# Row one-hots of an expert-gate kernel written code-major, by eight one-source VectorE instructions

## The chip, the cores and the metric

The kernel runs on the 8 NeuronCores of one Trainium2 chip, each core on its own share of the tokens, with no exchange between cores. The metric is device time in microseconds (us) of the slowest core. Rows of a profile come from one profiled execution, from its slowest core, core 4.

## The reference

Two layers, each added to its input after a layer norm: a local attention over a window of five tokens, and a product-key expert layer, which is where the change lies. Per token and head (8 heads) it finds the 8 best of 64 keys in two halves, adds the two lists to 64 pairs, keeps the 8 best pairs, and uses their 64 expert numbers:

```python
scores, idx = jax.lax.top_k(sim, K)
all_scores = (scores[0][..., :, None] + scores[1][..., None, :]).reshape(b, s, NH, K * K)
all_idx = (idx[0][..., :, None] * NK + idx[1][..., None, :]).reshape(b, s, NH, K * K)
sc, pk = jax.lax.top_k(all_scores, K)
indices = jnp.take_along_axis(all_idx, pk, axis=-1)
wd = down[indices]
hmid = jnp.einsum('bnd,bnhkd->bnhk', inputs, wd)
hmid = jax.nn.sigmoid(sc) * jax.nn.gelu(hmid, approximate=False)
wu = up[indices]
return jnp.einsum('bnhk,bnhkd->bnd', hmid, wu)
```

## The kernel before

The kernel gathers no expert rows. It computes the hidden value of every token for all 4096 experts that can be reached, multiplies it by a dense gate that is zero for the experts not chosen, and multiplies by the whole `up` table. A core has 1024 tokens: 4 groups of 256, each worked on in 16 steps.

The dense gate of 8 tokens at a time (`PS` = 8) is a product of one-hots: an expert's number is split into a row code (0 to 127) and a column code (0 to 31, in one of two halves). For each token, `rows_hot` (slot by row code, fp16) is the stationary operand and `cols_gate` (slot by column code, times the gate, in two fp16 parts) the moving one; their product sums over the slots. So one step's `gates` is 8 tokens x 2 parts = 16 matmuls of 128x128 weights on 64 moving columns. Before the change a one-hot is laid out with the 8 tokens innermost: in `rows_hot` the 128 codes of one token stand 8 fp16 elements apart, and so do the 64 columns of `cols_gate`.

After the attention part come rounds `r` = -2 to 4 over `s_` = 0 to 15. In round `r` TensorE does, in this order in each step: `hidden` of group r+2 (12 matmuls, line 815), `gates` of group r+1 (line 827), `add_up` of group r (12 matmuls, line 797), and twice a round `choice_scores` (line 767). VectorE does in each step: `one_hots` of the next step (line 1294, waits until the gates of two steps earlier are done, since there are two buffers), `weigh` (line 1324: hidden values times the gates in PSUM), `first_parts` (line 1304: `cols_gate`), and one of eight pieces of the choice of experts for a later group (lines 1222 to 1279). ScalarE does the gelu and rounds the weighed values (`wgt_hi`, line 980); GpSimd (POOL) subtracts to get `wgt_lo` (line 609), and weighs the keys (line 600). Order on each engine is the order written; engines meet through semaphores. Rounds -1, 0, 1 and 2 have gates; only 0 and 1 have all three matmul sets; round 2 has neither `hidden` nor choices, round -1 no `add_up`. Round 3 is `add_up` alone.

At the start POOL writes the constant `iota_rows` (line 521) that `one_hots` compares with.

Of the kernel before, what the change touches and what calls it, by code (L numbers as in the profile page):

```python
# [19 lines left out]
def window_attention_peer_kernel(  # L20
# [20 lines left out]
    f16 = mybir.dt.float16  # L41
    f32r = mybir.dt.float32r
    ALU = mybir.AluOpType
    ACT = mybir.ActivationFunctionType
    AX = mybir.AxisListType

    P = 128
    STEPS, _, NB, H = x_tiles.shape
    S = out.shape[1]
    HC = H // P  # L50
# [20 lines left out]
    HK = NK // 2  # L71
    ST = 16
    CS, PS = CH // ST, P // ST
# [5 lines left out]
    with ctx:  # L79
        def sb(name, shape, dt=f32):  # L80
            return ctx.enter_context(nc.sbuf_tensor(name, shape, dt))

        def sem(name):
            return ctx.enter_context(nc.semaphore(name))
# [11 lines left out]
        ident = sb("ident", [P, P])  # L96
        counted_sb = sb("counted_sb", [P, STEPS])
        iota8 = sb("iota8", [P, K])
        iota_rows = sb("iota_rows", [P, P, PS], f16)
        iota_cols = sb("iota_cols", [P, 2 * HK, PS], f16)  # L100

        c_sb = sb("c_sb", [P, HC])
# [41 lines left out]
        codesT = [sb(f"codesT{i}", [P, 2, P // 2], f16) for i in range(2)]  # L144
        gateT = [sb(f"gateT{i}", [P, P // 2]) for i in range(2)]
        gate_parts = [sb(f"gate_parts{i}", [P, PARTS, P // 2], f16) for i in range(2)]

        rows_hot = [sb(f"rows_hot{i}", [P, P, PS], f16) for i in range(2)]
        cols_hot = [sb(f"cols_hot{i}", [P, 2 * HK, PS], f16) for i in range(2)]
        cols_gate = [sb(f"cols_gate{i}", [P, PARTS, 2 * HK, PS], f16) for i in range(2)]  # L150
        early = ExitStack()
# [78 lines left out]
        ps_gate = [bank[5], bank[6]]  # L230
# [94 lines left out]
        hits_ready = sem("hits_ready")  # L325
# [22 lines left out]
        def wait(eng, s, value):  # L348

            if value > 0:  # L350
                eng.wait_ge(s, value)
# [163 lines left out]
        def _(pool):  # L515
            g = nc.gpsimd
# [1 line left out]
            g.memset(band[:, :], 0.0).then_inc(const_step, 1)  # L518
            g.iota(iota8[:, :], [[1, K]], base=0, channel_multiplier=0,
                   allow_small_or_imprecise_dtypes=True).then_inc(const_step, 1)  # L520
            g.iota(iota_rows[:, :, :], [[1, P], [0, PS]], base=0, channel_multiplier=0,
                   allow_small_or_imprecise_dtypes=True).then_inc(const_step, 1)
            g.iota(iota_cols[0:P // 2, :, :], [[1, 2 * HK], [0, PS]], base=0, channel_multiplier=0,
                   allow_small_or_imprecise_dtypes=True).then_inc(const_step, 1)
# [5 lines left out]
                            base=0, pattern=[[-1, P]], channel_multiplier=1).then_inc(const_step, 1)  # L530
            g.affine_select(out=band[:, :], in_=band[:, :], compare_op=ALU.is_ge, fill=FAR,
                            base=W, pattern=[[-1, P]], channel_multiplier=1).then_inc(const_step, 1)
            pool.wait_ge(const_step, 8)
            g.affine_select(out=band[:, :], in_=band[:, :], compare_op=ALU.is_ge, fill=FAR,
                            base=W, pattern=[[1, P]], channel_multiplier=-1).then_inc(const_step, 1)
# [87 lines left out]
        def _(pe):  # L623
            mm = nc.tensor.matmul
# [194 lines left out]
            def gates(q):  # L819

                s_ = q % ST
                wait(pe, hits_ready, q + 1)
                wait(pe, first_ready, q + 1)
                wait(pe, gated, q - 1)
                for j in range(PS):
                    for m in range(PARTS):
                        last = mm(ps_gate[s_ % 2][:, j * 2 * HK:(j + 1) * 2 * HK], rows_hot[s_ % 2][:, :, j],  # L827
                                  cols_gate[s_ % 2][:, m, :, j], start=(m == 0), stop=(m == PARTS - 1))
                last.then_inc(gate_done, 1)

            def experts(half, par):
                r = 2 * half + par
                for s_ in range(ST):
                    u = s_ // TS
                    if is_group(r + 2) and s_ % TS == 0:
                        choice_scores(2 * (r + 2) + u)
                    if s_ == 0 and is_group(r - 1):
                        add_up(r - 1, ST - 1)
                    if is_group(r + 3) and s_ == INPUT_AT:
                        group_input(r + 3)  # L840
                    for d in hidden_at(r, s_):
                        hidden(d)
                    if is_group(r + 1):
                        gates(ST * (r + 1) + s_)
                    if s_ > 0 and is_group(r):
                        add_up(r, s_ - 1)
                    if is_group(r + 1) and s_ == CODES_AT[1]:
                        turn_codes(2 * (r + 1) + 1)
                    if is_group(r + 2) and s_ == CODES_AT[0]:
                        turn_codes(2 * (r + 2))  # L850
                    if r == GROUPS:
                        break
# [165 lines left out]
        def _(dve):  # L1018
            v = nc.vector
# [267 lines left out]
            def one_hots(q, n, s_):  # L1287

                u, j = s_ // TS, PS * (s_ % TS)
                if s_ % TS == 0:  # L1290
                    wait(dve, ct_read, n + 1)
                wait(dve, gate_done, q - 1)
                for hits, iota, a_ in ((rows_hot, iota_rows, 0), (cols_hot, iota_cols, 1)):
                    last = v.tensor_tensor(hits[s_ % 2][:, :, :], iota[:, :, :],  # L1294
                                           codesT[u][:, a_, j:j + PS].unsqueeze(1).broadcast_to(iota.shape), ALU.is_equal)
                last.then_inc(hits_ready, 1)
            def first_parts(q, n, s_):

                u, j = s_ // TS, PS * (s_ % TS)
                if s_ % TS == 0:  # L1300
                    wait(dve, split_step, n + 1)
                wait(dve, hits_ready, q + 1)
                shape = [P, PARTS, 2 * HK, PS]
                v.tensor_tensor(cols_gate[s_ % 2][:, :, :, :], cols_hot[s_ % 2][:, :, :].unsqueeze(1).broadcast_to(shape),  # L1304
                                gate_parts[u][:, :, j:j + PS].unsqueeze(2).broadcast_to(shape),
                                ALU.mult).then_inc(first_ready, 1)
# [20 lines left out]
            def experts(half, par):  # L1327
                r = 2 * half + par
                for s_ in range(ST):
                    u = s_ // TS  # L1330
                    if s_ == 1 and is_group(r - 1):
                        finish(r - 1, half if par else half - 1, 1 - par)
                    g, b = (r + 1, s_ + 1) if s_ < ST - 1 else (r + 2, 0)
                    if is_group(g):
                        one_hots(ST * g + b, 2 * g + b // TS, b)
                    q = ST * (r + 1) + s_ - 1
                    if 0 <= q < ST * GROUPS:
                        weigh(q)
                    if r == GROUPS - 1:
                        split_last(ST * r + s_, s_, r % 2)  # L1340
                    if is_group(g):
                        first_parts(ST * g + b, 2 * g + b // TS, b)
                    if is_group(r + 3) and s_ == INPUT_AT:
                        group_low(r + 3)
                    n = 2 * (r + 2) + u - (1 if s_ % TS < 2 else 0)
                    if (s_ >= 2 and is_group(r + 2)) or (s_ < 2 and is_group(r + 1)):
                        choices[(s_ - 2) % TS](n)
# [78 lines left out]
```

## Time and profile before

| what | us |
|---|---|
| median of 3 runs (681.99 to 689.71) | 682.18 |
| profiled execution, own time | 682.69 |
| its span on core 4 (other cores 677.4 to 680.1) | 680.9 |
| TensorE matmul busy | 593.7 (87%) |
| VectorE busy | 606.8 (89%) |
| ScalarE busy | 291.0 (43%) |
| GpSimd busy | 261.3 (38%) |
| TensorE on the chain that ended last | 44% of the span |
| VectorE on that chain | 10% of the span |

The span runs from the first to the last instruction; the time has 1.8 us more around it. Busy shares are means over stages that differ; matmuls overlap, so TensorE's busy time says little of its speed. The chain names what the last instruction was waiting for, step by step back. It stops short of the start, so its shares don't add up to 100%.

### The profile page before, as it was taken

The numbers are of one execution on the slowest core, as the hardware profiler recorded it, in microseconds if no ns is written. First come the engines' busy times: TensorE is split into PE (matmuls) and PEld (weight loads), VectorE is DVE, ScalarE is ACT, GpSimd is POOL, SyncE is SP. The second block draws the span as 40 slices with busy tenths as digits, with TensorE's granted clock in tenths as the row PEclk, the third lists the DMA queues.
The fourth block names the chain that finished last, engine by engine and source line by source line (L and its number), as shares of the span: only waits on it lengthen the run. The fifth ranks groups of instructions, "written<-read, shape, count | busy, mean of one in ns | idle before, by whom it ended". The sixth has DMA issues, their size and how long they took to land.

```text
span 680.9 us, 12591 instructions; the slowest of 8 cores (677.4 to 680.9 us)
## 1 busy us (share of the span) xinstructions
PE 593.7 (87%) x4216; PEld 549.9 (81%) x4216; DVE 606.8 (89%) x1920; ACT 291.0 (43%) x718; POOL 261.3 (38%) x212
## 2 busy tenths in 40 slices
PE   4797788787787888659689999999999999999997
PEld 3697688776686777658479897998989989999987
DVE  3499999999999999994999999998998988999943
ACT  2486676766666666523442122322323223221132
POOL 4115555555555554520740101343332433433300
PEclk9598979988989998959988898899999999979999
DMA  6035753233223212003643122333323333123253
GB/s 171 2 105 167 226 158 92 90 111 107 92 81 109 63 63 77 1 2 123 218 154 95 62 84 88 93 97 105 119 84 126 98 105 120 52 78 94 78 153 110
DMA packets 46672, 69.00 MB, mean 101 GB/s; under 512 B 5264, under 2 KB 21648, under 8 KB 46608
## 3 DMA queue, kind: packets, MB, share of 16 engines
q1 hardware_dynamic: 46608, 68.20, 32.4%
q8 instruction: 34, 0.56, 0.3%
q14 instruction: 30, 0.25, 0.1%
HBM read 56.64 MB, written 11.53 MB: 100 GB/s over the span
## 4 chain that ended last, share of the span: by engine, by line
PE 44%; DVE 10%; issue 1%; DMA 1%; ACT 0%; DVEq 0%; SPq 0%
PE bank L827 16%; PE bank L797 13%; PE bank L815 10%; PE bank L767 3%; DVE topi L1228 1%; DVE cols_gate L1304 1%; DVE rows_hot L1294 1%; PE bank L741 1%; DVE grid L1324 1%; DVE besti L1250 1%; DMA up_lo<-up_lo_scratch 1%; DVE cols_hot L1294 1%; DVE top L1222 1%; DVE hot L1258 1%; DVE hot L1266 0%
## 5 line engine op out<-in xcount | busy, mean ns | idle before, releaser
L827 PE MATMUL bank<-cols_gate,rows_hot 128*128 128x64 f16 x1024 | 136.7, 302 | 6.3 <-DVE cols_gate L1304 5.8
L827 PEld LDWEIGHTS bank<-cols_gate,rows_hot 128*128 128x128 f16 x1024 | 120.2, 146 | 11.5 <-issue 6.2
L609 POOL TENSOR_TENSOR wgt_lo<-grid,wgt_hi 128x512 fp32r<-128x512 f32 x48 | 70.5, 1470 | 127.4 <-ACT wgt_hi L980 127.4
L692 PE MATMUL bank<-ln_hi,wgt_lo 128*128 128x256 f32 x272 | 67.3, 330 | 41.0 <-DVE ln_lo L1131 40.8
L980 ACT ACTIVATE wgt_hi<-grid 128x512 fp32r<-128x512 f32 x64 | 40.6, 635 | 137.1 <-PE bank L797 115.5
L692 PEld LDWEIGHTS bank<-ln_hi,wgt_lo 128*128 128x128 f32 x272 | 52.1, 223 | 52.8 <-DVE ln_lo L1131 52.8
L567 POOL TENSOR_TENSOR hot<-hot,flat 128x512 f32<-128x512 f32 x31 | 39.7, 1279 | 112.7 <-DVE flat L1121 112.7
L815 PE MATMUL bank<-ln_hi,down_hi 128*128 128x256 f32 x256 | 80.8, 316 | 1.6 <-DMA down_lo<-down_lo_scratch 1.5
L960 ACT ACTIVATE grid<-bank 128x512 f32<-128x512 f32 x64 | 38.3, 601 | 98.8 <-PE bank L815 97.9
L797 PE MATMUL bank<-up_hi,wgt_hi 128*128 128x256 f32 x256 | 78.6, 307 | 1.4 <-DVE xres L1285 0.9
L815 PE MATMUL bank<-ln_lo,down_hi 128*128 128x256 f32 x256 | 76.3, 298 | 0.0
L815 PE MATMUL bank<-ln_hi,down_lo 128*128 128x256 f32 x256 | 76.1, 297 | 0.0
L797 PE MATMUL bank<-up_lo,wgt_hi 128*128 128x256 f32 x256 | 73.4, 287 | 0.0
L797 PE MATMUL bank<-up_hi,wgt_lo 128*128 128x256 f32 x256 | 73.2, 286 | 0.0
L1324 DVE TENSOR_TENSOR grid<-grid,bank 128x512 f32<-128x512 f32 x64 | 70.2, 1097 | 1.8 <-PE bank L827 1.8
L1294 DVE TENSOR_TENSOR rows_hot<-iota_rows,codesT 128x1024 f16<-128x1024 f16 x64 | 51.6, 806 | 12.6 <-PE bank L827 10.8
L707 PE MATMUL bank<-wgt_hi,ln_hi 128*128 128x258 f32 x272 | 58.6, 312 | 2.4 <-DVE flat L1180 2.4
L1304 DVE TENSOR_TENSOR cols_gate<-cols_hot,gate_parts 128x1024 f16<-128x1024 f16 x64 | 56.4, 881 | 0.1
L815 PEld LDWEIGHTS bank<-ln_hi,down_hi 128*128 128x128 f32 x256 | 53.1, 208 | 4.0 <-DMA down_lo<-down_lo_scratch 2.5
L815 PEld LDWEIGHTS bank<-ln_lo,down_hi 128*128 128x128 f32 x256 | 53.2, 208 | 1.2 <-issue 1.2
L908 ACT ACTIVATE flat<-flat,nbias,rstd 128x256 f32<-128x256 f32 x68 | 37.2, 596 | 39.7 <-DVE nbias L1109 39.6
L797 PEld LDWEIGHTS bank<-up_hi,wgt_hi 128*128 128x128 f32 x256 | 50.3, 196 | 3.4 <-DVE wgt_lo L1313 2.7
(143 smaller groups left out, 1516.6 us busy)
## 6 DMA issues: line engine op xcount, KB each, us to landing
down_lo<-down_lo_scratch SPq DMA_DIRECT2D x64, 256.0 KB, 2.9
up_lo<-up_lo_scratch SPq DMA_DIRECT2D x64, 256.0 KB, 2.7
flat<-x_tiles SPq DMA_DIRECT2D x34, 256.0 KB, 3.0
grid<-down_t SPq DMA_DIRECT2D x16, 256.0 KB, 4.5
down_lo_scratch<-down_lo SPq DMA_DIRECT2D x16, 256.0 KB, 3.7
grid<-up_c SPq DMA_DIRECT2D x16, 256.0 KB, 4.3
up_lo_scratch<-up_lo SPq DMA_DIRECT2D x16, 256.0 KB, 2.7
flat<-w_query SPq DMA_DIRECT2D x4, 512.0 KB, 9.2
```

Source lines behind the costliest of these rows:

```text
L567: g.tensor_tensor(acc_mid[:, 0, :], acc_mid[:, 0, :], l2, ALU.add).then_inc(stats_added, 1)
L609: g.tensor_tensor(wgt_lo[s_ % 2][:, :, :].rearrange(tokens, b=ST), grid[d // ST % 2][:, :, s_, :, :].rearrange("p b c t -> p c b t"), wgt_ ...
L692: last = mm(ps_g[:, m, :], w, x_, start=(t_ == 0), stop=(t_ == len(terms) - 1))
L707: last = mm(ps_v[b], x_, w, start=(t_ == 0), stop=(t_ == len(terms) - 1))
L797: last = mm(ps_y[:, u, :], w, t_, start=(s_ == 0 and m == 0), stop=(s_ == ST - 1 and m == len(terms) - 1))
L815: last = mm(ps_hid[s_ % 2][:, c * GT:(c + 1) * GT], w, x_, start=(m == 0), stop=(m == len(terms) - 1))
L827: last = mm(ps_gate[s_ % 2][:, j * 2 * HK:(j + 1) * 2 * HK], rows_hot[s_ % 2][:, :, j], cols_gate[s_ % 2][:, m, :, j], start=(m == 0), sto ...
L960: a(grid[d // ST % 2][:, :, d % ST, :, :].rearrange("p b c t -> p c b t"), ps_hid[d % 2][:, :].rearrange("p (c b t) -> p c b t", c=CS, b=S ...
L980: a(wgt_hi[s_ % 2][:, :, :].rearrange(tokens, b=ST), grid[r % 2][:, :, s_, :, :].rearrange("p b c t -> p c b t"), ACT.Copy).then_inc(wgt_r ...
L1294: last = v.tensor_tensor(hits[s_ % 2][:, :, :], iota[:, :, :], codesT[u][:, a_, j:j + PS].unsqueeze(1).broadcast_to(iota.shape), ALU.is_equal)
L1304: v.tensor_tensor(cols_gate[s_ % 2][:, :, :, :], cols_hot[s_ % 2][:, :, :].unsqueeze(1).broadcast_to(shape), gate_parts[u][:, :, j:j + PS] ...
L1324: v.tensor_tensor(block_, block_, ps_gate[b % 2][:, :].rearrange("p (t s c) -> p t s c", s=ST, c=CS), ALU.mult).then_inc(gated, 1)
```

## The change

The 8 tokens of a step and the 128 row codes change places in `rows_hot`, so that one token's 128 codes lie side by side. One comparison of 1024 elements, with the codes as a second tensor, becomes eight comparisons of 128 elements, each with the token's code as a per-partition scalar. `iota_rows` shrinks to 128 elements. `cols_hot` and `cols_gate` keep their layout.

```diff
-        iota_rows = sb("iota_rows", [P, P, PS], f16)
+        iota_rows = sb("iota_rows", [P, P], f16)
...
-        rows_hot = [sb(f"rows_hot{i}", [P, P, PS], f16) for i in range(2)]
+        rows_hot = [sb(f"rows_hot{i}", [P, PS, P], f16) for i in range(2)]
...
-            g.iota(iota_rows[:, :, :], [[1, P], [0, PS]], base=0, channel_multiplier=0,
+            g.iota(iota_rows[:, :], [[1, P]], base=0, channel_multiplier=0,
...
-                        last = mm(ps_gate[s_ % 2][:, j * 2 * HK:(j + 1) * 2 * HK], rows_hot[s_ % 2][:, :, j],
+                        last = mm(ps_gate[s_ % 2][:, j * 2 * HK:(j + 1) * 2 * HK], rows_hot[s_ % 2][:, j, :],
                                   cols_gate[s_ % 2][:, m, :, j], start=(m == 0), stop=(m == PARTS - 1))
...
-                for hits, iota, a_ in ((rows_hot, iota_rows, 0), (cols_hot, iota_cols, 1)):
-                    last = v.tensor_tensor(hits[s_ % 2][:, :, :], iota[:, :, :],
-                                           codesT[u][:, a_, j:j + PS].unsqueeze(1).broadcast_to(iota.shape), ALU.is_equal)
-                last.then_inc(hits_ready, 1)
+                for k in range(PS):
+                    v.tensor_scalar(rows_hot[s_ % 2][:, k, :], iota_rows[:, :], codesT[u][:, 0, j + k:j + k + 1], None, ALU.is_equal)
+                v.tensor_tensor(cols_hot[s_ % 2][:, :, :], iota_cols[:, :, :],
+                                codesT[u][:, 1, j:j + PS].unsqueeze(1).broadcast_to(iota_cols.shape),
+                                ALU.is_equal).then_inc(hits_ready, 1)
```

## Rows read from the trace of the kernel before

**Rows 1.** Windows, rounds -1 to 2: length, busy by engine, granted clock, DMA

```profile
351.00:424.00 73.00, 67.20 (x472) 61.46 (x472) 71.06 (x231) 13.19 (x34) 4.25 (x5) 0.91 0.29 92
424.00:505.00 81.00, 80.60 (x635) 77.86 (x634) 76.10 (x226) 23.73 (x51) 30.93 (x23) 0.98 0.32 102
505.00:590.00 85.00, 85.00 (x664) 80.48 (x664) 75.69 (x226) 22.47 (x48) 32.45 (x23) 1.00 0.31 100
590.00:646.00 56.00, 55.82 (x442) 54.73 (x440) 55.10 (x66) 10.96 (x22) 23.05 (x18) 0.94 0.27 81
```

**Rows 2.** Chain of waits, two pieces of round 0: start, length, what

```profile
444.80 1.99 PE bank L827 x16
...
448.22 1.43 PE bank L815 x12
```

**Rows 3.** Timeline of VectorE, one step of round 0: start, duration, what

```profile
443.98 0.67 DVE L1294 TENSOR_TENSOR rows_hot<-iota_rows,codesT 128x1024 f16<-128x1024 f16 x1
444.57 0.41 DVE L1294 TENSOR_TENSOR cols_hot<-iota_cols,codesT 128x512 f16<-128x512 f16 x1
...
448.81 0.67 DVE L1294 TENSOR_TENSOR rows_hot<-iota_rows,codesT 128x1024 f16<-128x1024 f16 x1
```

**Rows 4.** Groups of instructions: small VectorE operations, total us, mean ns

```profile
L1034 DVE TENSOR_SCALAR bs<-bs 128x2 uint32<-128x2 uint32 x1 | 0.2, 169 | 0.0
L1115 DVE TENSOR_SCALAR rstd<-rstd,counted_sb 128x2 f32<-128x2 f32 x34 | 7.5, 220 | 0.0
L1121 DVE TENSOR_SCALAR flat<-flat,mv,rstd 128x256 f32<-128x256 f32 x68 | 25.0, 410 | 1.4 <-DVE rstd L1115 0.2
L1180 DVE TENSOR_SCALAR flat<-flat,bqk_sb 128x128 f32<-128x128 f32 x1 | 0.3, 286 | 0.0
L1059 DVE TENSOR_TENSOR flat<-pair 128x256 f32<-128x256 f32 x1 | 0.4, 420 | 0.0
```

**Rows 5.** Timeline of VectorE: one-source instructions following each other without a wait

```profile
45.18 0.73 DVE L1121 TENSOR_SCALAR flat<-flat,mv,rstd 128x256 f32<-128x256 f32 x2
...
419.10 0.20 DVE L1252 TENSOR_SCALAR pos<-besti 128x64 uint32<-128x64 uint32 x1
419.21 0.19 DVE L1253 TENSOR_SCALAR pos<-besti 128x64 uint32<-128x64 uint32 x1
```

**Rows 6.** Windows, line 827 alone, two steps: length, PE, PEld, granted clock

```profile
356.75:358.70 1.95, 1.88 (x16) 1.88 (x16) 0.50 0.39 89
449.60:451.60 2.00, 2.00 (x16) 1.76 (x16) 1.00 0.65 242
```

**Rows 7.** Windows, line 815 alone, one step: the same columns

```profile
358.70:361.40 2.70, 2.67 (x12) 2.64 (x12) 0.50 0.43 149
```

**Rows 8.** Groups of instructions: the three fp16 operations, mean over 64

```profile
L1304 DVE TENSOR_TENSOR cols_gate<-cols_hot,gate_parts 128x1024 f16<-128x1024 f16 x64 | 56.4, 881 | 0.1
L1294 DVE TENSOR_TENSOR rows_hot<-iota_rows,codesT 128x1024 f16<-128x1024 f16 x64 | 51.6, 806 | 12.6 <-PE bank L827 10.8 <-DVE pos L1253 0.9
L1294 DVE TENSOR_TENSOR cols_hot<-iota_cols,codesT 128x512 f16<-128x512 f16 x64 | 38.8, 606 | 0.0
```

**Rows 9.** Lines 1294 and 1304 alone: duration ns min/median/max

```profile
L1294 DVE TENSOR_TENSOR rows_hot<-iota_rows,codesT x64: 661/684/1826, 350.9 to 641.9; 128x1024 f16<-128x1024 f16 x64
L1294 DVE TENSOR_TENSOR cols_hot<-iota_cols,codesT x64: 408/418/1547, 351.5 to 642.5; 128x512 f16<-128x512 f16 x64
L1304 DVE TENSOR_TENSOR cols_gate<-cols_hot,gate_parts x64: 670/694/1769, 352.1 to 643.9; 128x1024 f16<-128x1024 f16 x64
```

**Rows 10.** Timeline of POOL and VectorE, one step of round 2

```profile
619.72 1.28 POOL L609 TENSOR_TENSOR wgt_lo<-grid,wgt_hi 128x512 fp32r<-128x512 f32 x1 [2.09 <-ACT wgt_hi L980]
620.06 1.49 DVE L1304 TENSOR_TENSOR cols_gate<-cols_hot,gate_parts 128x1024 f16<-128x1024 f16 x1
```

**Rows 11.** Timeline of the start: POOL's constant, TensorE's first transposes

```profile
1.21 1.94 POOL L521 IOTA iota_rows<- 128x1024 f16 x1
...
10.89 0.58 PEld L665 LDWEIGHTS bank<-ident,flat 128*128 128x128 f32 x4
```

## The prediction

> **What bounds the kernel now.** The page's shares (VectorE 89% busy, TensorE 87%) can't tell which of the two sets the pace, so I cut the span by rounds and read the windows [rows 1]; the reader should set each busy time against the length of its window. In round -1 VectorE is busy 71.06 of 73.0 us: it sets the end there. In rounds 0 and 1 TensorE is busy 80.60 of 81.0 and all of 85.0 us, VectorE 76.10 and 75.69: TensorE sets the end, with VectorE only 4.9 and 9.3 us behind. In round 2 both are full, 55.82 and 55.10 of 56.0. The chain of waits shows what TensorE's 4.85 us per step consist of [rows 2]: gates 1.99 from 444.80, `hidden` 1.43 from 448.22, and the 1.43 between them `add_up`. VectorE starts its steps at the same distance, 443.98 to 448.81 us, 4.83 [rows 3]. So the two engines run nearly level through 295 us, and the change touches both: it may take time from TensorE's gates, and it puts instructions on VectorE. The question is what the lagging of the two becomes.
>
> **VectorE: what is removed.** One instruction per step, 64 in all. From its start to the start of `cols_hot` it takes 444.57 - 443.98 = 0.59 us [rows 3]; I use 0.60, since its median duration is 0.684 [rows 9] and some 0.08 of that overlaps the next instruction.
>
> **VectorE: what is added.** Eight one-source comparisons of 128 fp16 elements with a per-partition scalar. The trace has none of that shape, so I build its price. (a) A one-source instruction on 2 elements with no such scalar took 169 ns; with one, 220 [rows 4]: the scalar costs some 50 ns. (b) With one scalar and 128 fp32 elements it took 286 [rows 4], 66 ns more for 126 more elements, 0.52 ns each. (c) Two of 256 elements with two scalars each, with no wait between them, took 0.73 us together [rows 5]; one alone has 0.41 [rows 4], so the second starts 0.73 - 0.41 = 0.32 after the first, and only 0.09 is hidden under the next: the scalar's price is paid each time. (d) 16-bit data: two-source work on 512 fp16 elements has a median of 418 ns [rows 9], on 256 fp32 elements 420 [rows 4]; 16 bits halve the time per element there. If the same holds with one source, 128 elements cost 33 ns in place of 66: 286 - 33 = 253 ns, and 253 - 85 = 0.167 us from start to start.
>
> Bounds: with no gain from 16 bits, 286 - 85 = 0.20; with the data free, as on 2 elements, 220 - 85 = 0.135; with the scalar free as well, 0.11, as the pair of lines 1252 and 1253 has it (419.10 to 419.21, 64 elements, no such scalar [rows 5]). I take 0.167, as each of its parts is in a row. Eight make 1.34 us, 0.74 more per step than the instruction removed; 16 steps a round make 11.8 us, 64 steps 47 us. The ends give 8 x 0.11 - 0.60 = 0.28 per step (4.5 a round) and 8 x 0.20 - 0.60 = 1.0 (16 a round).
>
> A rule of the Trainium skill gives another price. By "VectorE: DVE Perf Modes", section "The TRN2 errata — SBUF-src ops pay a fixed extra latency per instruction", an SBUF instruction takes 58 cycles plus the elements over the mode's rate at 0.96 GHz; for 128 elements at four a cycle that is an estimate of 94 ns, eight in 0.75 us, 0.15 more per step than now. The sum by it would be near 685 us. The trace speaks against it here: the rows with a per-partition scalar lie higher on each of the two counts, duration and spacing.
>
> **TensorE: what is changed.** 16 matmuls a step load their 128 weights from neighbouring elements in place of elements 16 bytes apart; their 64 moving columns stay 16 bytes apart. The gates take 1.88 us of matmul time at granted clock 0.50 (1.2 GHz) and 2.00 at 1.00 (2.4 GHz) [rows 6], while the 12 matmuls of line 815 take 2.67 at the lower level [rows 7] and 1.43 in round 0, whose mean is 0.98 [rows 1, 2]. So the array's clock doesn't set the gates' 0.12 us apiece; something that doesn't follow that clock does, and the reads with a step are what they have and line 815 has not. Which of the two reads it is, the trace can't tell. Bounds: nothing gained, if the moving side sets it (line 815 also has 0.12 per pair with its weights side by side); down to 16 x 0.03 = 0.48 us a step if 64 columns go at the rate of 256 in 0.12. I see no reason for a loss: columns and instructions stay. I take the middle, some 1.1 to 1.3 us. It doesn't enter the sum, as the next part shows.
>
> **The sum, round by round.** VectorE's work, with 11.8 us added, against the window's length [rows 1]:
> - round -1: 71.06 + 11.8 = 82.9 against 73.0: +9.9
> - round 0: 76.10 + 11.8 = 87.9 against 81.0: +6.9
> - round 1: 75.69 + 11.8 = 87.5 against 85.0: +2.5
> - round 2: 55.10 + 11.8 = 66.9 against 56.0: +10.9
>
> Together +30.2 us. In every round VectorE now passes TensorE's busy time even with the gates as slow as now (80.6, 85.0, 55.8), so a faster gate series only turns into waiting; it is the cover that VectorE's 17 idle us give that is used up. 682.69 + 30.2 = 712.9 for the profiled execution; the median lies 0.5 lower: 712.4, rounded to 712.
>
> **What the sum takes as unchanged.** VectorE's busy time holds waiting. `wgt_lo` on POOL ran from 619.72 to 621.00, and `cols_gate`, started at 620.06, took 1.49 us in place of 0.69 [rows 10]: the two don't run together. Over all 64 steps, mean less median [rows 8, 9] is 0.122 for `rows_hot`, 0.188 for `cols_hot` and 0.187 for `cols_gate`, 31.8 us in all. `rows_hot` then takes part for 1.34 instead of 0.60 us of a step (the three together 2.3 instead of 1.55), which argues for up to half as much again, +16 us; eight short instructions and a new phase could also let POOL's work fall beside other instructions: half less, -16 us. I keep it as it is and put both in the range.
>
> **Queues and edits at nothing.** Behind the eight instructions on VectorE stand `cols_hot`, `weigh` and `cols_gate`; for the first and last TensorE's next gates wait, for `weigh` ScalarE's rounding in round 0 to 2 and the second next gates. All are moved back by 0.74, which is the sum above. No DMA is touched, and SP's queue isn't. `iota_rows` takes 1.94 us on POOL at the start and will take less; it ends at 3.15, POOL's other constants follow, and TensorE first uses one at 10.89 [rows 11], so up to 1.9 us less there is hidden by what TensorE does until then. A loss of that cover could give at most those 1.9 us back. Round 3 has no one-hots.
>
> **Rivals.**
> - *The scalar is cheap.* If short 16-bit comparisons follow at 0.11 us, 4.5 us a round are added: 75.6, 80.6, 80.2 and 59.6 against 73, 81, 85 and 56, from +1 (if TensorE's gates get faster and let rounds 0 and 1 shrink) to +6: 683 to 689. For it: lines 1252 and 1253, which have no scalar. Against: the instructions with one, all higher [rows 4, 5]. The rule of the Trainium skill above lies on its side.
> - *TensorE's gain comes through.* This is the faster end. It decides from the point where VectorE's step is no longer than TensorE's shortened one: price 0.11 and half of the waiting for POOL gone. Then +1 - 16 = -15 us, 667. For it: TensorE does set the end in rounds 0 and 1. Against: it needs two favourable prices at once. The Trainium skill ("Advanced Engine Details and Errata", section "SBUF Cachelines") has 16-byte lines and a penalty for each access that goes to another line, by which the weights' step of 16 bytes is the worst case and the gates would get faster; that the gates don't follow the array's clock agrees with it.
> - *The comparison isn't run fast.* Twice the 66 ns of (b): 286 + 66 - 85 = 0.27 a piece, 25 us a round: 96, 101, 101 and 80, +83: 765. Against: (b) and (c) agree on 0.52 ns an element (286 + 66 + 50 = 402, and 410 is there).
> - *The gates don't get faster at all.* Then the change has done only its VectorE half; VectorE's sum already passes TensorE's, so the time is the forecast's, 712.
>
> **How the numbers follow.** Forecast case, VectorE sets the pace at 0.135 to 0.20 a piece: chance 0.78, 712. Its own ends: 0.20 gives 87.1, 92.1, 91.7 and 71.1, +47, 729; 0.135 gives 7.7 us a round, 78.8, 83.8, 85 (TensorE's) and 62.8, +15.4, 697; the waiting for POOL moves 712 to 697 or 728. Taken together 692 to 742. Cheap scalar 0.13, faster 0.05, slow comparison 0.04. The range 690 to 740 leaves out most of the last three. About 2% (13.6 us, 696 upward) is what a measurement of this kernel can tell from no change: slower 0.80 (the forecast case but its lowest edge, and the slow comparison), within 2% 0.16, faster 0.04.
>
> **What would show it.** In the profile after: the eight comparisons start 0.16 to 0.20 us apart; windows of one round are 1 to 11 us longer with VectorE busy for all of them; TensorE's idle time before the gates is released by `cols_gate` of line 1304 or its successor in rounds 0 and 1 too; mean less median of `cols_hot` and `cols_gate` stays near 0.19. The gates' 1.99 us per step falls, or not, without effect. The prediction is wrong if the spacing is near 0.11, or if the waiting for POOL shrinks by more than the eight instructions cost; also if TensorE, idle between its series, is granted the lower clock often, at which `hidden` takes 2.67 in place of 1.43 [rows 2, 7]: that would make it slower still.

## The result and the profile after

The changed kernel takes 717.64 us (median of 10 runs, 716.14 to 722.21). The kernel before, run beside it, has a median of 688.46 (10 runs, 681.38 to 700.72), and the ratio is 1.048 with a 95% interval of 1.0435 to 1.0525. In some of the runs of before one half of the chip showed a lower clock; the ratio leaves those out, the median doesn't. The profiled execution took 716.69 us against 682.69, 34.0 more.

Windows of the rounds -1 to 2, cut at the first `rows_hot` of each; columns as in [rows 1]:

```profile
349.00:428.00 79.00, 66.04 (x452) 59.74 (x452) 77.34 (x335) 13.11 (x34) 3.14 (x4) 0.81 0.27 80
428.00:521.00 93.00, 88.52 (x649) 81.53 (x648) 91.11 (x340) 23.49 (x51) 27.90 (x22) 0.92 0.29 93
521.00:609.00 88.00, 84.47 (x663) 78.61 (x662) 86.54 (x337) 22.22 (x48) 30.33 (x22) 1.00 0.32 97
609.00:683.00 74.00, 61.92 (x469) 58.84 (x468) 72.33 (x184) 11.44 (x23) 23.60 (x19) 0.86 0.23 65
```

VectorE (the third busy time) now fills every window but for 1.5 to 1.9 us. TensorE, which had 80.60 of 81.0 and 85.0 of 85.0 in the middle two [rows 1], is idle for 4.5 and 3.5. Taken from the start of a round's first `rows_hot` to that of the next (the last to the end of its gates), the rounds compare so:

| round | before us | after us | added | forecast |
|---|---|---|---|---|
| -1 | 68.66 | 79.50 | +10.8 | +9.9 |
| 0 | 81.18 | 92.39 | +11.2 | +6.9 |
| 1 | 83.82 | 88.19 | +4.4 | +2.5 |
| 2 | 63.62 | 73.62 | +10.0 | +10.9 |
| sum | 297.28 | 333.70 | +36.4 | +30.2 |

The forecast's windows [rows 1] don't quite coincide with these rounds, so the additions are compared, not the lengths. Ahead of the rounds the execution after was 1.8 us shorter and behind them 0.6, which leaves the 34.0. The 1.8 can't be put down to the smaller `iota_rows`: the eight cores of before alone start their rounds at 348.8 to 350.9 us, those of after at 348.1 to 350.5.

The chain of waits of round 0, where [rows 2] had TensorE alone, goes from one VectorE instruction to the next, through both one-hots, `weigh` (`grid`) and `cols_gate`:

```profile
442.32 1.00 DVE grid L1325
443.32 1.30 DVE cols_gate L1305
...
446.65 1.30 DVE rows_hot L1294 x8
447.96 0.33 DVE cols_hot L1295
...
449.20 0.68 DVE cols_gate L1305
...
454.98 0.67 DVE cols_gate L1305
```

The page's shares of the chain, 44% TensorE and 10% VectorE before, have changed places. (The page is that of core 3, whose span is the same to 0.1 us; on core 6, whose rows stand here otherwise, the chain has 37% VectorE and 16% TensorE.)

```profile
DVE 44%; PE 9%; issue 4%; ACT 0%; DVEq 0%
```

The three fp16 operations alone, duration in ns as min/median/max, answer to [rows 9]:

```profile
L1294 DVE TENSOR_SCALAR rows_hot<-iota_rows,codesT x512: 225/248/1373, 349.1 to 678.5; 128x128 f16<-128x128 f16 x171
L1295 DVE TENSOR_TENSOR cols_hot<-iota_cols,codesT x64: 406/417/447, 350.4 to 678.7; 128x512 f16<-128x512 f16 x64
L1305 DVE TENSOR_TENSOR cols_gate<-cols_hot,gate_parts x64: 668/689/1406, 350.9 to 680.0; 128x1024 f16<-128x1024 f16 x64
```

and their groups with the total busy time and the mean, answering to [rows 8]:

```profile
L1294 DVE TENSOR_SCALAR rows_hot<-iota_rows,codesT 128x128 f16<-128x128 f16 x512 | 127.6, 324 | 2.0 <-PE bank L827 0.9 <-DVE pos L1253 0.2
...
L1305 DVE TENSOR_TENSOR cols_gate<-cols_hot,gate_parts 128x1024 f16<-128x1024 f16 x64 | 47.5, 742 | 0.1
...
L1295 DVE TENSOR_TENSOR cols_hot<-iota_cols,codesT 128x512 f16<-128x512 f16 x64 | 26.7, 418 | 0.0
```

The maximum of `cols_hot` fell from 1547 ns to 447: it never waits any more. `rows_hot` grew from 51.6 us to 127.6, and mean less median, which stands for waiting here as in the prediction, shows where it sits now: (324 - 248) x 512 = 38.9 us in the comparisons, (742 - 689) x 64 = 3.4 in `cols_gate`, together 42.4 with the 0.1 of `cols_hot`, where before had 31.8. The timeline has both kinds of step, and TensorE's gates of one step:

```profile
433.05 2.52 POOL L600 TENSOR_TENSOR hot<-hot,topf 128x512 f32<-128x512 f32 x2 [28.44 <-DVE hot L1258]
433.07 3.52 DVE L1294 TENSOR_SCALAR rows_hot<-iota_rows,codesT 128x128 f16<-128x128 f16 x8
...
446.57 1.39 DVE L1294 TENSOR_SCALAR rows_hot<-iota_rows,codesT 128x128 f16<-128x128 f16 x8
...
444.73 2.02 PE L827 MATMUL bank<-cols_gate,rows_hot 128*128 128x64 f16 x16 [1.23 <-DVE cols_gate L1305]
```

With no POOL instruction beside them, eight comparisons take 1.39 us; less one duration and divided by seven that is (1.39 - 0.248) / 7 = 0.163 us from start to start. With two POOL instructions beside them eight took 3.52. The timeline of that step, narrowed to the middle of the second POOL instruction, has a single comparison, which began with it and lasted to its end:

```profile
434.27 1.29 POOL L600 TENSOR_TENSOR hot<-hot,topf 128x512 f32<-128x512 f32 x1
434.29 1.33 DVE L1294 TENSOR_SCALAR rows_hot<-iota_rows,codesT 128x128 f16<-128x128 f16 x1
```

So it is throughout: 38 of the 512 comparisons take over 0.8 us, the others under 0.35, and each of the 38 ends 50 to 55 ns after a POOL instruction does, 26 after `wgt_lo` (line 609) and 12 after the weighing of keys (line 600).

The 16 gate matmuls took 2.02 us from first start to last end, where a step of before (from 444.64) took 2.15; by the start times of the records that is 0.115 us apiece in place of 0.123. Line 827 with what TensorE waited for ahead of it, us and times:

```profile
its engine sat idle before it (us, times) until:
...
  DVE cols_gate L1305: 28.8, 23
```

Most of these 28.8 us lie in rounds -1 and 2; by the waits of the two windows in the middle, rounds 0 and 1 have 2.5 each. There TensorE is not far behind VectorE.

### The profile page after: what moved, and what is told of

It is laid out like the page before. It is cut to its first block, busy times and chain, and to the rows that moved or that the text cites. A ratio compares the mean times of both kernels' runs of the same rounds, so it can differ in the third digit from the quotient of the medians.

```text
span 714.9 us, 13039 instructions; the slowest of 8 cores (709.7 to 714.9 us)
## 1 busy us (share of the span) xinstructions
PE 610.2 (85%) x4216; PEld 558.8 (78%) x4216; DVE 654.8 (92%) x2368; ACT 290.5 (41%) x718; POOL 252.2 (35%) x212
## 4 chain that ended last, share of the span: by engine, by line
DVE 44%; PE 9%; issue 4%; ACT 0%; DVEq 0%
DVE rows_hot L1294 16%; DVE cols_gate L1305 6%; DVE grid L1325 5%; PE bank L797 4%; DVE topi L1228 3%; DVE cols_hot L1295 3%; DVE top L1222 2%; PE bank L815 2%; PE bank L827 2%; DVE hot L1258 1%; DVE part L1274 1%; DVE besti L1250 1%; DVE best L1245 1%; PE bank L741 1%; DVE pair L1243 1%
## 5 line engine op out<-in xcount | busy, mean ns | idle before, releaser
L827 PE MATMUL bank<-cols_gate,rows_hot 128*128 128x64 f16 x1024 | 129.1, 294 | 26.4 <-DVE cols_gate L1305 25.4
L827 PEld LDWEIGHTS bank<-cols_gate,rows_hot 128*128 128x128 f16 x1024 | 111.6, 116 | 35.2 <-issue 30.2
L1294 DVE TENSOR_SCALAR rows_hot<-iota_rows,codesT 128x128 f16<-128x128 f16 x512 | 127.5, 322 | 2.0 <-PE bank L827 0.5
L692 PEld LDWEIGHTS bank<-ln_hi,wgt_lo 128*128 128x128 f32 x272 | 51.9, 222 | 51.6 <-DVE ln_lo L1131 51.5
L797 PE MATMUL bank<-up_hi,wgt_hi 128*128 128x256 f32 x256 | 82.0, 320 | 1.3 <-DVE xres L1285 0.9
L797 PE MATMUL bank<-up_hi,wgt_lo 128*128 128x256 f32 x256 | 76.6, 299 | 0.0
L815 PEld LDWEIGHTS bank<-ln_hi,down_hi 128*128 128x128 f32 x256 | 56.7, 222 | 4.2 <-DMA down_lo<-down_lo_scratch 2.4
L815 PEld LDWEIGHTS bank<-ln_lo,down_hi 128*128 128x128 f32 x256 | 56.6, 221 | 1.4 <-issue 1.4
L815 PEld LDWEIGHTS bank<-ln_hi,down_lo 128*128 128x128 f32 x256 | 56.4, 220 | 0.0
L797 PEld LDWEIGHTS bank<-up_hi,wgt_hi 128*128 128x128 f32 x256 | 53.7, 210 | 3.4 <-DVE wgt_lo L1314 2.5
L797 PEld LDWEIGHTS bank<-up_lo,wgt_hi 128*128 128x128 f32 x256 | 53.5, 209 | 0.2 <-issue 0.2
```

The source lines that it names most:

```text
L692: last = mm(ps_g[:, m, :], w, x_, start=(t_ == 0), stop=(t_ == len(terms) - 1))
L797: last = mm(ps_y[:, u, :], w, t_, start=(s_ == 0 and m == 0), stop=(s_ == ST - 1 and m == len(terms) - 1))
L815: last = mm(ps_hid[s_ % 2][:, c * GT:(c + 1) * GT], w, x_, start=(m == 0), stop=(m == len(terms) - 1))
L1294: v.tensor_scalar(rows_hot[s_ % 2][:, k, :], iota_rows[:, :], codesT[u][:, 0, j + k:j + k + 1], None, ALU.is_equal)
```

## Experiments

**Which side of the gate matmul sets its time.** Theory: the weights' 16-byte step costs, and the moving side's too. Rival: one of them is free. Of each edit only the part of a line that changes is shown, here and below.

`weights_side`, an edit to the kernel before:

```diff
-rows_hot[s_ % 2][:, :, j],
+rows_hot[s_ % 2][:, :, :].rearrange("p a b -> p (a b)")[:, j * P:(j + 1) * P],
```

> The kernel before, VectorE untouched; only TensorE's stationary operand is read from neighbouring elements (it gets the wrong codes, so the gates computed are not the reference's). It is the TensorE half of the change alone. My theory now (the moving operand, still read with a step of 16 bytes, sets the pace of the gates): spacing of the gate matmuls 0.115 us as in the changed kernel, against 0.123 before; 16 x 0.008 = 0.13 us a step, over the 32 steps of rounds 0 and 1 some 4 us: 676 to 682 us, a ratio of 0.99 to 1.0. Theory of the prediction (a middle gain of 0.7 to 0.9 us a step): spacing near 0.07 us and 20 us less, limited by VectorE to some 670.

`moving_side`, an edit to the kernel before:

```diff
-cols_gate[s_ % 2][:, m, :, j], start
+cols_gate[s_ % 2][:, m, :, :].rearrange("p a b -> p (a b)")[:, j * 2 * HK:(j + 1) * 2 * HK], start
```

> The kernel before, VectorE untouched; only TensorE's moving operand is read from neighbouring elements, the weights stay 16 bytes apart (the columns are mixed up, so the gates are not the reference's). If the moving side alone set the 0.123 us, the spacing falls far below 0.10. If both reads cost about the same and run side by side, the weights still hold it at 0.10 to 0.12 and the time stays at 676 to 682 us.

`both_side` has both edits, on the kernel before.

> The kernel before, VectorE untouched; both operands of the gate matmuls are read from neighbouring elements (contents mixed up, so the gates are not the reference's). My theory: only now the spacing falls, to 0.03 to 0.07 us, and the gates from 1.97 to some 0.5 to 1.1 us a step. The time then falls only as far as VectorE lets it: rounds 0 and 1 from 81 and 84 us to VectorE's own 76, round 2 and round -1 unchanged: 682 - 12 = 670. Rival (TensorE's share comes through in all rounds): 48 steps x 1 us = 635.

One step of round 0 from each, in the timeline: start, time from the first start to the last end, and the 16 matmuls. First `weights_side`:

```profile
448.23 2.02 PE L827 MATMUL bank<-cols_gate,rows_hot 128*128 128x64 f16 x16
```

then `moving_side`:

```profile
446.68 1.14 PE L827 MATMUL bank<-cols_gate,rows_hot 128*128 128x64 f16 x16 [1.25 <-issue]
```

then `both_side`:

```profile
445.98 0.71 PE L827 MATMUL bank<-cols_gate,rows_hot 128*128 128x64 f16 x16
```

By the start times of the records the matmuls follow each other at 0.115, 0.061 and 0.029 us. Neither side is free, but they don't add up: the slower one sets nearly all of the time, and it is the moving side. With the weights alone side by side, as in the change, the moving side's 0.115 stays, and 0.008 is gained. Of the two outcomes written down for `moving_side` the first came: it falls far below 0.10, and the weights' step holds it at 0.061. That the spacing would fall only with both edits, as expected of `both_side`, missed by that. `both_side` takes 0.029 at granted clock 1.00 and some 0.052 at 0.50, while the other two keep their 0.061 and 0.115 at either level: only without either step do the gates follow the array's clock.

The times: `weights_side` 688.23 (4 runs, 676.90 to 693.52), `moving_side` 670.98 (668.08 to 675.71), `both_side` 670.03 (669.14 to 670.74). None of the three has a ratio to before on record, and `weights_side` spread too widely to tell its 4 us from nothing. Why the second gain, of `moving_side` to `both_side`, is worth nothing shows in the windows of `both_side`: VectorE has the whole of every round but for 0.6 to 1.9 us.

```profile
350.00:418.00 68.00, 43.09 (x457) 36.78 (x456) 66.34 (x220) 13.12 (x34) 4.62 (x5) 0.90 0.32 101
418.00:498.00 80.00, 71.12 (x650) 65.43 (x649) 78.12 (x233) 23.48 (x51) 28.67 (x22) 0.80 0.35 103
498.00:576.00 78.00, 70.16 (x640) 63.45 (x638) 76.68 (x207) 21.84 (x47) 28.24 (x22) 0.81 0.38 109
576.00:632.00 56.00, 37.60 (x435) 34.76 (x435) 55.41 (x84) 10.66 (x23) 28.42 (x18) 0.89 0.26 77
```

**The two halves of the change apart.** `eight_stepped` is the changed kernel with the weights read 16 bytes apart as before, so it has VectorE's half alone:

```diff
-rows_hot[s_ % 2][:, j, :],
+rows_hot[s_ % 2][:, :, :].rearrange("p a b -> p (a b)").rearrange("p (c t) -> p c t", t=PS)[:, :, j],
```

> The changed kernel's eight VectorE instructions, but TensorE reads its weights 16 bytes apart as before (mixed up, so the gates are not the reference's). It is the VectorE half of the change alone. My theory: VectorE sets the pace in every round, so the time is the changed kernel's within 3 us, a ratio to before of 1.04 to 1.055. Rival (the faster weight reads gave back part of the loss): some 4 to 15 us more than the changed kernel, a ratio of 1.06 or over.

`eight_both_side` is the changed kernel with the moving edit of `moving_side` as well, so that TensorE gets the whole gain.

> The changed kernel, and TensorE's moving operand is read from neighbouring elements as well (columns mixed up, so the gates are not the reference's). My theory: the gate matmuls go at 0.03 us in place of 0.115, 1.4 us a step less on TensorE, and next to nothing comes of it, since VectorE with its eight comparisons sets the pace in every round: within 8 us of the changed kernel, and 45 us over the same reads with VectorE's one instruction (670). Rival (TensorE still holds part of rounds 0 to 2): 15 to 40 us less than the changed kernel.

`after_again` is the changed kernel once more, on the chip of the second of these.

> The changed kernel as it is, for the comparison on the same chip: 714 to 720 us, eight comparisons 0.163 us apart.

`eight_stepped` took 718.83 us (4 runs, 715.25 to 719.74), its median within the changed kernel's own range; the ratio that its expectation names is not on record. `eight_both_side` took 715.45 (ratio to before 1.0405, 1.0351 to 1.0459), `after_again` 718.27 (1.0426, 1.0405 to 1.0446). The gates' time can be 2.13, 2.02 or 0.71 us a step, and the kernel's stays the same within 3.4 us. One step of `eight_stepped` in the timeline:

```profile
445.13 2.13 PE L827 MATMUL bank<-cols_gate,rows_hot 128*128 128x64 f16 x16 [1.23 <-DVE cols_gate L1305]
```

and of `eight_both_side`:

```profile
449.24 0.71 PE L827 MATMUL bank<-cols_gate,rows_hot 128*128 128x64 f16 x16
```

So the whole loss is VectorE's half, and a faster gate series only turns into waiting, as the prediction had it.

**What a comparison costs.** `eight_constant` is the changed kernel with a number in the instruction in place of the per-partition scalar:

```diff
-codesT[u][:, 0, j + k:j + k + 1], None, ALU.is_equal)
+float(16 * k), None, ALU.is_equal)
```

> The changed kernel, but the eight comparisons take a constant in place of the token's code (so the gates are not the reference's): the per-partition scalar alone is removed. My theory: start to start 0.11 us in place of 0.163, 64 x 8 x 0.053 = 27 us less work on VectorE, which sets the pace in every round: 686 to 692 us. Rival (the number of instructions is the price, not the scalar): spacing stays above 0.15 and the time above 710 us.

`eight_wide` is the changed kernel with its source in fp32:

```diff
-iota_rows = sb("iota_rows", [P, P], f16)
+iota_rows = sb("iota_rows", [P, P])
```

> The changed kernel, but the constant that is compared with is fp32 in place of fp16; the result stays fp16. My theory (step (d) of the prediction: 16 bits halve the 0.52 ns an element): each comparison takes some 33 ns more, 0.196 us from start to start, 64 x 8 x 0.033 = 17 us more than the changed kernel. Rival (for 128 elements the data's width is lost in the fixed price): spacing stays at 0.163 and the time too.

A series of eight with no POOL instruction beside it, in the timeline of `eight_constant`:

```profile
353.75 0.91 DVE L1294 TENSOR_SCALAR rows_hot<-iota_rows 128x128 f16<-128x128 f16 x8
```

and of `eight_wide`:

```profile
367.75 1.65 DVE L1294 TENSOR_SCALAR rows_hot<-iota_rows,codesT 128x128 f16<-128x128 f32 x8
```

By the median of their start times these are 0.102 and 0.196 us from start to start, at median durations of 187 and 278 ns. So of the changed kernel's 0.163 the per-partition scalar is 0.061, and the 16-bit source saves 0.033, just the 33 ns of the prediction's step (d). `eight_constant` took 689.14 us (10 runs, 687.98 to 697.68), ratio 1.000 (0.9983 to 1.0017), as expected: without the scalar, the eight instructions cost the kernel nothing that can be measured. 512 x 0.061 = 31 us of comparing went from VectorE and some 29 from the time (the ratio of `after_again` less this one, 0.0426 x 689). That the two are near is chance: the waiting, too, is 8 us less than in the changed kernel (34.5 by mean less median), and 7 us came back as idle time of VectorE, as TensorE has no idle time in rounds 0 and 1 of that kernel. `eight_wide` took 741.50 (739.35 to 743.62), ratio 1.0762 (1.0718 to 1.0805), 23 us above `after_again` where 512 x 0.033 = 17 were expected. The spacing was as expected, the sum 6 us short. The slowest cores' traces place the 6: within the four rounds `eight_wide` takes 20.3 us more than `after_again` (354.45 against 334.15), with 4 us more waiting by mean less median (45.5 against 41.5) and VectorE idle for as long (6.6 and 6.8); behind the rounds, where TensorE finishes alone, it takes 35.6 in place of 32.1, at a granted clock of 0.77 in place of 1.00.

**What the waiting for POOL costs.** `eight_pool_short` (the changed kernel) and `before_pool_short` (the kernel before) have POOL's `wgt_lo` subtraction shortened to a sixteenth, which leaves out the lower part of most weights:

```diff
-wgt_lo[s_ % 2][:, :, :].rearrange(tokens, b=ST),
-grid[d // ST % 2][:, :, s_, :, :].rearrange("p b c t -> p c b t"),
-wgt_hi[s_ % 2][:, :, :].rearrange(tokens, b=ST), ALU.subtract)
+wgt_lo[s_ % 2][:, :, :].rearrange(tokens, b=ST)[:, :, 0:1, :],
+grid[d // ST % 2][:, 0:1, s_, :, :].rearrange("p b c t -> p c b t"),
+wgt_hi[s_ % 2][:, :, :].rearrange(tokens, b=ST)[:, :, 0:1, :], ALU.subtract)
```

> The changed kernel, but POOL subtracts only a sixteenth of each piece of the weighed values (so the lower part of most weights is stale and the output is not the reference's); its instruction is short and no longer in VectorE's way. My theory: of the 42 us that VectorE waits for POOL (mean less median of rows_hot and cols_gate) nearly all that stands in rounds 0 to 2 goes, and as VectorE sets the pace the time falls by 30 to 38: 679 to 688 us. Rival (that waiting only fills time in which VectorE would have waited for TensorE): under 10 us less.

> The kernel before with the same shortening of POOL's subtraction (output again not the reference's). My theory: VectorE loses some 25 us of waiting, but TensorE sets the pace in rounds 0 and 1 and holds round 2 as well (3.41 us a step), so the time moves little: 674 to 682 us. Rival (VectorE and its waiting for POOL set the pace before the change too): 655 to 662.

`eight_pool_short` took 695.89 us (695.07 to 696.84), ratio 1.0097 (1.0069 to 1.0124): some 23 us less than the changed kernel (0.0426 - 0.0097 = 0.033, times 689), where 30 to 38 were expected. Its windows of the rounds, on core 2, tell why:

```profile
348.00:428.00 80.00, 70.79 (x457) 63.89 (x456) 78.07 (x338) 13.11 (x34) 3.40 (x5) 0.68 0.28 83
428.00:513.00 85.00, 85.00 (x616) 78.75 (x616) 81.14 (x340) 22.06 (x48) 9.99 (x21) 0.81 0.30 93
513.00:598.00 85.00, 85.00 (x681) 80.44 (x680) 80.55 (x336) 23.30 (x50) 10.41 (x23) 1.00 0.36 105
598.00:660.00 62.00, 58.70 (x481) 57.55 (x480) 59.06 (x184) 11.90 (x25) 7.42 (x19) 0.94 0.30 80
```

In rounds 0 and 1 TensorE has no idle time and VectorE 4 us: once the waiting is gone TensorE sets the end again, so the rest of the gain isn't seen. (TensorE's granted clock is 0.81 in round 0 here, 0.92 in the changed kernel's window.) Round -1, which has no `wgt_lo`, stays at 79.60 us; rounds 0, 1 and 2 fall from 92.39, 88.19 and 73.62 to 84.53, 85.28 and 61.84. The comparisons' own mean falls from 324 to 274 ns at the same median; the 12 still prolonged are those beside line 600:

```profile
L1294 DVE TENSOR_SCALAR rows_hot<-iota_rows,codesT 128x128 f16<-128x128 f16 x512 | 102.3, 274 | 7.2 <-PE bank L827 5.3 <-DVE pos L1253 0.7
```

`before_pool_short` took 686.43 (685.85 to 697.75; before 689.48 beside it, no ratio with an interval). 674 to 682 had been expected, by the level of another chip, and missed. In its rounds 0 and 1 TensorE has no idle time, so VectorE's waiting is worth nothing there; these are core 0's windows, and on core 3, one of the slowest, TensorE fills both rounds as well:

```profile
416.00:496.00 80.00, 80.00 (x609) 74.42 (x609) 69.92 (x226) 22.26 (x48) 14.20 (x21) 0.98 0.31 97
496.00:581.00 85.00, 85.00 (x664) 80.48 (x664) 68.88 (x226) 22.41 (x48) 15.79 (x22) 1.00 0.33 103
```

By mean less median the shortening took some 22 us of waiting from the kernel before and 28 from the changed one; the first gained about 3 us, the second 23. The edit also hands `wgt_lo` to TensorE earlier, but TensorE's waits for it came to 1.4 us in the two middle windows of the changed kernel, so at most that much of the gain is due to it.

**A version that beats both.** `pairs` takes the side-by-side layout for TensorE on both operands and keeps one two-source instruction each for `rows_hot`, `cols_hot` and `cols_gate`. The codes and the gate parts are stored twice, so that the second source repeats in pairs of neighbouring elements. The core of the edit to the kernel before:

```diff
-codesT = [sb(f"codesT{i}", [P, 2, P // 2], f16) for i in range(2)]
+codesT = [sb(f"codesT{i}", [P, 2, P // 2, 2], f16) for i in range(2)]
...
-gate_parts = [sb(f"gate_parts{i}", [P, PARTS, P // 2], f16) for i in range(2)]
+gate_parts = [sb(f"gate_parts{i}", [P, TS, PARTS, PS, 2], f16) for i in range(2)]
...
-rows_hot = [sb(f"rows_hot{i}", [P, P, PS], f16) for i in range(2)]
-cols_hot = [sb(f"cols_hot{i}", [P, 2 * HK, PS], f16) for i in range(2)]
-cols_gate = [sb(f"cols_gate{i}", [P, PARTS, 2 * HK, PS], f16) for i in range(2)]
+rows_hot = [sb(f"rows_hot{i}", [P, PS, P], f16) for i in range(2)]
+cols_hot = [sb(f"cols_hot{i}", [P, PS, 2 * HK], f16) for i in range(2)]
+cols_gate = [sb(f"cols_gate{i}", [P, PARTS, PS, 2 * HK], f16) for i in range(2)]
...
-last = v.tensor_tensor(hits[s_ % 2][:, :, :], iota[:, :, :],
-                       codesT[u][:, a_, j:j + PS].unsqueeze(1).broadcast_to(iota.shape), ALU.is_equal)
+half = iota.shape[1] // 2
+last = v.tensor_tensor(hits[s_ % 2][:, :, :].rearrange("p t (c d) -> p t c d", d=2),
+                       iota[:, :].rearrange("p (c d) -> p c d", d=2).unsqueeze(1).broadcast_to([P, PS, half, 2]),
+                       codesT[u][:, a_, j:j + PS, :].unsqueeze(2).broadcast_to([P, PS, half, 2]), ALU.is_equal)
```

> Both one-hots and the gated columns are laid out with an element's neighbours side by side for TensorE, but still written by one two-source VectorE instruction each: every code and every gate value is stored twice, so that VectorE's second source also has two neighbours to read. ScalarE and POOL write twice as many codes and gate parts. My theory: VectorE's instructions take as long as before (0.60, 0.34 and 0.60 us from start to start), the gate matmuls go at 0.03 us as with both sides side by side, and VectorE sets the pace: 668 to 673 us, a ratio of 0.98. Rival: repeating a source in pairs halves VectorE's rate (rows_hot 1.13 us and cols_gate 1.13 in place of 0.60): 1.3 us a step more, some 730 us.

It took 668.33 us (5 runs, 666.83 to 668.93) against 689.48 for before, ratio 0.969 (0.9666 to 0.9715). Its line of `rows_hot`, with min/median/max in ns:

```profile
L1297 DVE TENSOR_TENSOR rows_hot<-iota_rows,codesT x64: 660/684/1815, 351.5 to 629.3; 128x1024 f16<-128x1024 f16 x64
```

Its gates in one step of round 0, in the timeline:

```profile
446.40 0.71 PE L828 MATMUL bank<-cols_gate,rows_hot 128*128 128x64 f16 x16
```

The median is the 684 ns of [rows 9]: the new pattern costs VectorE nothing, and the gates have the 0.71 us of `both_side`. The four rounds take 283.0 us on core 2 (68.16, 80.69, 77.97 and 56.20) against 297.28 before: rounds 1 and 2, where TensorE's gates had the most to give, lost 5.9 and 7.4 of it.

## Why the prediction held, and where it missed

712 had been forecast, 717.64 came, inside the range; VectorE sets the pace, as the likeliest case had it. Two terms were off, the waiting and the cover, and one step, the gates' gain, failed. Step by step:

- *The price of a comparison* was right: 253 ns and 0.167 us from start to start forecast, 248 and 0.163 measured. The parts hold as well: the scalar costs 0.061 (step (a) had some 50 ns), the 16-bit source saves 0.033. 8 x 0.163 - 0.60 = 0.70 a step, 11.3 us a round, against 0.74 and 11.8. Round -1, nearly without POOL, shows it almost bare: +10.8. VectorE's busy time grew from 606.8 to 654.8, by 48.0, where 47 had been added; but that also holds what waiting gained and lost, so it doesn't bear on the price.
- *The rule weighed against it.* The trace speaks for the row with a scalar: 0.163. The estimate of 94 ns was worked out from the Trainium skill ("VectorE: DVE Perf Modes", section "The TRN2 errata — SBUF-src ops pay a fixed extra latency per instruction"). The runs agree with it only as a spacing and only without a per-partition scalar: `eight_constant`'s 0.102 us from start to start, at a duration of 187 ns.
- *VectorE takes over in each round* was right: the windows, the chain, and the two halves apart (`eight_stepped`, `eight_both_side`). TensorE waits for `cols_gate` in rounds 0 and 1 as well, but for 2.5 us in each only: its own work is nearly as long there, as `eight_pool_short` shows. The rival that a cheap scalar would leave the time as it was is what `eight_constant` shows to be true of a kernel without one.
- *"What the sum takes as unchanged"* was mis-sized. The waiting for POOL was forecast at 31.8 us as before, with 0.19 a step staying in `cols_hot` and `cols_gate`; it measured 42.4, and nearly all of it moved into the eight comparisons, leaving 0.00 and 0.05 in the other two. The argument for more (the three operations take 2.3 us of a step in place of 1.55) was written down and put in the range, not in the sum. Round 0 was missed most, +11.2 against +6.9, and it is among the rounds in which shortening POOL's subtraction gains: 7.9 us there, 2.9 in round 1, 11.8 in round 2, none in round -1. Against the 10.6 us of growth stand 4.4 that `weigh` and line 1258 lost (means 1097 to 1061 ns x 64, 1492 to 1227 x 8), 2 by which the comparisons were cheaper, and some 3 in smaller items. That VectorE's work came out near the sum is luck to that extent.
- *The cover* is what made the sum short. "... it is the cover that VectorE's 17 idle us give that is used up": it was taken as used up whole. Windows cut at the rounds themselves have these sums, before and then after:

```profile
sum 297.28, PE 290.85 PEld 276.69 DVE 278.46 ACT 70.98 POOL 91.92; mean PE 72.71 PEld 69.17 DVE 69.62 ACT 17.74 POOL 22.98
sum 333.69, PE 300.68 PEld 278.48 DVE 327.14 ACT 70.26 POOL 84.97; mean PE 75.17 PEld 69.62 DVE 81.78 ACT 17.57 POOL 21.24
```

VectorE was busy 48.7 us more, where the sum had 47.2, and idle (length less busy time, DVE) 18.8 before and 6.6 after, so 12.3 of cover went, where the sum had 17. The shortfall of 6.2 (36.4 less 30.2) is thus 1.5 of work and nearly 5 of idle time that stays, 1.5 to 1.9 us in each round, which the forecast had set at nothing without a reason.

- *The gates' gain* is a step that failed. "I take the middle, some 1.1 to 1.3 us" a step; the 16 matmuls take 16 x 0.115 = 1.84 in place of 16 x 0.123 = 1.97. The upper bound was right and its reason too: the moving side sets it. A middle between two bounds was the wrong choice for something that is the larger of two times: that one side costs nothing or that it costs all were the two likely answers. It cost the forecast nothing, because TensorE is hardly on the path any more, as the forecast had said.
- *TensorE's lower clock*, set down as a sign of more time, came without the time. The four rounds were granted 0.81, 0.93, 1.00 and 0.86, against 0.90, 0.98, 1.00 and 0.95 before. But core 3 of the same execution had 0.81 in round 0, in place of 0.93, and took 90.66 us for it where core 6 took 92.39.
- *The line rule.* `both_side` and its two halves show that each 16-byte step slows the reads, 0.029 to 0.061 and 0.115 us. That agrees with the penalty that the Trainium skill ("Advanced Engine Details and Errata", section "SBUF Cachelines") has for accesses that each go to another line. The prediction had drawn from it that the weights were the worst case; the moving side is the worse one here. No run tried another step, so that a line of 16 bytes is the reason is not shown.

Why `cols_hot` never waits now, the trace shows in part. Of the 38 prolonged comparisons 32 are among the first three of their eight, and of the 27 POOL instructions that start beside a series 21 start beside the first three: POOL's work falls at the head of the series, and is over when `cols_hot` comes. Before, 8 of the 11 prolonged `cols_hot` had a POOL instruction that started beside the one `rows_hot` ahead of it. What sets POOL's starting time there stays open.

## What to carry to other kernels

Before splitting one instruction into several, price the pieces from rows with the same kind of operand: without its per-partition scalar the split costs nothing here. Where two engines are level in a stretch, a gain on one is worth no more than the other's idle time there, and a layout must be won without giving work to that other one; here, storing the small operand in pairs did both. If an operand layout limits a matmul, test each operand's side alone and both together, since the slower side hides the other.

## What the runs showed of the hardware

- A 128x128 fp16 matmul on 64 columns takes 0.123 us from start to start with both operands read 16 bytes apart, 0.115 with only the moving one so, 0.061 with only the weights so, and 0.029 with neither (0.052 at the lower granted clock).
- A per-partition scalar costs a VectorE comparison of 128 fp16 elements 0.061 us on top of 0.102, also when eight follow each other without a wait; an fp32 source costs 0.033 more.
- A two-source fp16 comparison keeps its 684 ns for 1024 elements when the second source repeats in pairs of neighbours.
- VectorE's waiting beside POOL's work doesn't spread over its instructions by their length: 39 of 42 us fell into the short comparisons, and 512-element `cols_hot` lost all it had. A comparison that meets a POOL instruction lasts until 50 to 55 ns after its end, 1.33 us in place of 0.25 in the row shown.
